# Reordering the per-engine programs of a two-layer attention and convolution kernel, with whole K and Q items and other transfer orders

**Trace summary.** How to read it: one execution, slowest core, us unless ns; L and a number is a source line. 1 busy time by engine, 2 the same in 40 slices (tenths; PEclk the granted TensorE clock), 3 DMA queues, 4 the chain that set the end, 5 groups by cost and what they waited for, 6 DMA issues and landing times.

```text
span 228.1 us, 9122 instructions
## 1 busy us (share of the span) xinstructions
PE 192.3 (84%) x4022; PEld 138.2 (61%) x4022; DVE 171.3 (75%) x461; ACT 110.0 (48%) x193; POOL 65.1 (29%) x68
## 2 busy tenths in 40 slices
PE   7686798899996997999998998987889739657883
PEld 5452546777674887547777894476768505546830
DVE  3535994899988487899979778989978786584652
ACT  2235556278676253394694414647532093533620
POOL 9899300036700000069300002490000068400000
PEclk9979999999999799999999999999999985988999
DMA  4915503132032023002032320020000000100002
GB/s 146 321 65 168 116 1 58 37 115 76 3 48 50 0 96 92 5 6 91 9 50 46 130 61 3 3 99 3 0 3 0 7 0 24 73 0 3 3 3 92
DMA packets 9079, 12.01 MB, mean 53 GB/s; under 512 B 1616, under 2 KB 5968, under 8 KB 9040
## 3 DMA queue, kind: packets, MB, share of 16 engines
q1 hardware_dynamic: 7952, 10.64, 16.0%
q10 hardware_dynamic: 1088, 0.79, 1.3%
HBM read 5.14 MB, written 4.19 MB: 41 GB/s over the span
## 4 chain that ended last, share of the span: by engine, by line
issue 47%; PE 17%; POOL 16%; DVE 11%; POOLq 5%; ACT 2%; DVEq 0%; ACTq 0%
PE bank L675 4%; PE bank L689 4%; PE bank L738 3%; POOL v_slots L1768 3%; POOL k_slots L1752 3%; POOL enh L1813 2%; DVE ahead L1462 2%; PE bank L598 1%; POOLq L1799 1%; POOLq L1804 1%; POOLq L1812 1%; POOL x2T L1803 1%; POOL up_d L1800 1%; PE bank L711 1%; POOL tapsel L1773 1%
## 5 line engine op out<-in xcount | busy, mean ns | idle before, releaser
L1798 POOL TENSOR_TENSOR x2T<-x2p 128x512 f32<-128x512 f32 x4 | 5.4, 1350 | 118.9 <-ACT x2p L1036 118.9
L1428 DVE TENSOR_TENSOR planes<-x2p 128x1088 f32<-128x1088 f32 x16 | 24.3, 1566 | 1.4 <-ACT x2p L1036 1.4
L1092 ACT ACTIVATE x2T<-bank 102x512 f32<-102x512 f32 x32 | 18.2, 595 | 11.9 <-PE bank L647 11.9
L689 PE MATMUL bank<-planes,x2T 102*32 102x32 f32 x1024 | 16.6, 235 | 5.7 <-issue 4.8
L675 PE MATMUL bank<-wT,tapsel 36*102 36x128 f32 x256 | 18.6, 279 | 1.5 <-issue 0.8
L647 PE MATMUL bank<-par,x2p 128*102 128x128 f32 x128 | 18.6, 283 | 1.2 <-DVE x_all L1566 0.6
L689 PEld LDWEIGHTS bank<-planes,x2T 102*32 102x32 f32 x1024 | 15.3, 126 | 6.7 <-issue 5.4
L538 PE MATMUL bank<-k_slots,q_half 128*32 128x128 f32 x512 | 18.1, 285 | 0.0
L1103 ACT ACTIVATE planes<-bank 102x512 f32<-102x512 f32 x16 | 9.6, 598 | 17.7 <-PE bank L675 17.7
L675 PEld LDWEIGHTS bank<-wT,tapsel 36*102 36x102 f32 x256 | 15.6, 164 | 3.8 <-issue 2.2
L565 PE MATMUL bank<-v_slots,probsT 128*32 128x128 f32 x512 | 17.3, 275 | 0.6 <-DMA v_slots<-v_mem 0.4
(11 more groups left out here) (160 smaller groups left out, 397.2 us busy)
## 6 DMA issues: line engine op xcount, KB each, us to landing
v_mem<-v_sb SPq DMA_DIRECT2D x4, 512.0 KB, 3.2
v_slots<-v_mem SPq DMA_DIRECT2D x28, 64.0 KB, 2.5
x_all<-in_x SPq DMA_DIRECT2D x3, 512.0 KB, 7.6
out<-x_all SPq DMA_DIRECT2D x3, 512.0 KB, 2.9
k_slots<-k_sb SPq DMA_DIRECT2D x18, 64.0 KB, 2.4
k_slots<-k_sb SPq DMA_DIRECT2D x24, 32.0 KB, 2.0
out<-x_all SPq DMA_DIRECT2D x2, 256.0 KB, 2.0
par<-in_par SPq DMA_DIRECT2D x1, 337.0 KB
```

Of the source, the lines that this page charges most:

```text
L689: ins = pe.matmul(ps_agg[n][i * C:(i + 1) * C, r * W:(r + 1) * W], x2T[0:REACH, at:at + C], band_v[0:REACH, row // R8, row % R8, i, :], st ...
L1092: act.activation(x2T[0:REACH, b * BANK:(b + 1) * BANK], ps_xT[b % 2][0:REACH, :], ACT.Copy) \
L1428: dve.tensor_tensor(plane(q), x2p[:, PW:PW + ROWS], x2p[:, PW + shift:PW + shift + ROWS], ALU.mult) \
```

**Timings so far.**

| What | us |
|---|---|
| Median of 3 runs (lowest to highest) | 230.73 (229.61 to 231.6) |
| The profiled execution's own time | 229.84 |
| Its span in the trace | 228.1 |
| TensorE (PE) busy | 192.3, 84% |
| VectorE (DVE) busy | 171.3, 75% |
| ScalarE (ACT) busy | 110.0, 48% |
| GpSimd (POOL) busy | 65.1, 29% |
| The 50 matmuls that run the clock up | 1.26 to 9.44 |

**Task.**

```python
def _L0_conv_ref(x, Wq, bq, Wk, bk, Wv, bv, Bbias):      # 4 heads, windows of 16 pixels
    xr = jnp.transpose(x, (0, 2, 3, 1)).reshape(B, nW, WINDOW, C)
    q = xr @ Wq.T + bq
    k = xr @ Wk.T + bk
    v = xr @ Wv.T + bv
    ...
    scores = jnp.einsum('bnhqd,bnhkd->bnhqk', Q, K) * scale + Bbias
    probs = jax.nn.softmax(scores, axis=-1)
    out = jnp.einsum('bnhqk,bnhkd->bnhqd', probs, V)
    ...
def _L1_conv_ref(x, gamma, beta, w1, b1, w2, b2):
    counts = _connection_counts(x)      # from |x - upsampled(downsampled x)|, between its least and its greatest value
    k = jnp.clip(counts.astype(jnp.int32), None, K2)
    ...
    sim = jnp.einsum('bchw,bcjhw->bjhw', xn, pn)          # 9 neighbours
    ...
    sel = (rank < k).astype(x.dtype)
    w = jnp.exp(sim_sorted) * sel
    w = w / (w.sum(axis=1, keepdims=True) + 1e-08)
    output = jnp.einsum('bcjhw,bjhw->bchw', patches_sorted, w)
    ...
    enhanced = output + nx
    h = jax.nn.relu(jnp.einsum('bchw,oc->bohw', enhanced, w1) + b1[None, :, None, None])
    ffn = jnp.einsum('bchw,oc->bohw', h, w2) + b2[None, :, None, None]
    return enhanced + ffn
...
x = x + _L0_conv_ref(_gn(x), ...)
x = x + _L1_conv_ref(_gn(x), ...)
```

**Change tried.** SyncE waits for the first parameters before it starts the loads of groups 1 to 3 and of the other parameters. K's and Q's projections, once two items each, become whole items. SyncE's program is cut into parts with an order of their own; V's store no longer waits for the values of the group before, though its spreading does, and each result is stored in two halves. The lists of TensorE, ScalarE and VectorE are reordered all through; the cut below keeps the first group's lists and two later places. 48 matmuls run the clock up instead of 50. What each item computes stays as it was.

```diff
-WARM = 50
+WARM = 48
...
                 sp.dma_start(par[i * C:(i + 1) * C, 0:SOON], by_image(par_d, i, 0, SOON)).then_inc(s_soon, 16)
+            sp.wait_ge(s_soon, 16 * SOON_PARTS)
             for g in range(1, G):
                 sp.dma_start(x_all[:, g * T:(g + 1) * T], images_of(x_d, g)).then_inc(s_xin[g], 16)
...
-            def step(ga, gs, gf):
-                if ga == 0:
+            def load_k(g):
+                if g == 0:
                     sp.wait_ge(s_zk, 1)
                     sp.wait_ge(s_k, 1)
                     for a in range(0, LABELS, 2):
                         first_half(sp, a)
-                    sp.wait_ge(s_vc, 2)
-                    sp.dma_start(v_mem, v_sb[:, :]).then_inc(s_vmem, 16)
-                    sp.wait_ge(s_k, 2)
-                    for a in range(LABELS):
-                        rows, over = slice(a * CL, (a + 1) * CL), (a + 2) % LABELS * T + BANK
+                    return
+                sp.wait_ge(s_k, 2 * g + 2)
+                for a in range(LABELS):
+                    rows = slice(a * CL, (a + 1) * CL)
+                    if a < LABELS - 2:
+                        sp.dma_start(bass.AP(k_slots[:, :].tensor, a * (CL * LABELS * T + T),
+                                             [[LABELS * T, CL], [2 * T + BANK, 2], [1, BANK]]),
+                                     k_sb[rows, :].rearrange("p (n t) -> p n t", n=2)).then_inc(s_kslots, 16)
+                    else:
+                        over = (a + 2 - LABELS) * T + BANK
+                        sp.dma_start(k_slots[rows, a * T:a * T + BANK], k_sb[rows, 0:BANK]).then_inc(s_kslots, 16)
                         sp.dma_start(k_slots[rows, over:over + BANK], k_sb[rows, BANK:T]).then_inc(s_kslots, 16)
+
+            def second_k_half():
+                sp.wait_ge(s_k, 2)
+                for a in range(LABELS):
+                    rows, over = slice(a * CL, (a + 1) * CL), (a + 2) % LABELS * T + BANK
+                    sp.dma_start(k_slots[rows, over:over + BANK], k_sb[rows, BANK:T]).then_inc(s_kslots, 16)
+
+            def store_v(g):
+                sp.wait_ge(s_vc, 2 * g + 2)
+                sp.dma_start(v_mem, v_sb[:, :]).then_inc(s_vmem, 16)
+
+            def load_v(g):
+                if g == 0:
                     sp.wait_ge(s_zv, 1)
-                    sp.wait_ge(s_vmem, 16)
-                    for a in range(0, LABELS, 2):
-                        spread_values(sp, a)
-                elif ga is not None:
-                    sp.wait_ge(s_k, 2 * ga + 2)
-                    for a in range(LABELS):
-                        rows = slice(a * CL, (a + 1) * CL)
-                        if a < LABELS - 2:
-                            sp.dma_start(bass.AP(k_slots[:, :].tensor, a * (CL * LABELS * T + T),
-                                                 [[LABELS * T, CL], [2 * T + BANK, 2], [1, BANK]]),
-                                         k_sb[rows, :].rearrange("p (n t) -> p n t", n=2)).then_inc(s_kslots, 16)
-                        else:
-                            over = (a + 2 - LABELS) * T + BANK
-                            sp.dma_start(k_slots[rows, a * T:a * T + BANK], k_sb[rows, 0:BANK]).then_inc(s_kslots, 16)
-                            sp.dma_start(k_slots[rows, over:over + BANK], k_sb[rows, BANK:T]).then_inc(s_kslots, 16)
-                    sp.wait_ge(s_vc, 2 * ga + 2)
-                    sp.wait_ge(s_pv, NB * ga)
-                    sp.dma_start(v_mem, v_sb[:, :]).then_inc(s_vmem, 16)
-                    sp.wait_ge(s_vmem, 16 * (ga + 1))
-                    for a in range(LABELS):
-                        spread_values(sp, a)
-                if gf is not None:
-                    if gf < G - 1:
-                        sp.wait_ge(s_fin, 2 * gf + 2)
-                        sp.dma_start(images_of(out_d, gf), xg(gf)).then_inc(s_out, 16)
-                    else:
-                        for n in range(2):
-                            sp.wait_ge(s_fin, 2 * gf + n + 1)
-                            sp.dma_start(images_of(out_d, gf)[:, n * BANK:(n + 1) * BANK], xg(gf, n * BANK, BANK)) \
-                              .then_inc(s_out, 16)
-
-            pipeline(sp, step)
-            sp.wait_ge(s_out, 16 * (G + 1))
+                after(sp, s_pv, g, NB, 0)
+                sp.wait_ge(s_vmem, 16 * (g + 1))
+                for a in range(0, LABELS, 2 if g == 0 else 1):
+                    spread_values(sp, a)
+
+            def store_result(g, n):
+                sp.wait_ge(s_fin, 2 * g + n + 1)
+                sp.dma_start(images_of(out_d, g)[:, n * BANK:(n + 1) * BANK], xg(g, n * BANK, BANK)).then_inc(s_out, 16)
+
+            load_k(0)
+            store_v(0)
+            second_k_half()
+            load_v(0)
+            load_k(1)
+            store_v(1)
+            load_v(1)
+            load_k(2)
+            store_v(2)
+            load_v(2)
+            load_k(3)
+            store_v(3)
+            store_result(0, 0)
+            load_v(3)
+            store_result(0, 1)
+            store_result(1, 0)
+            store_result(1, 1)
+            store_result(2, 0)
+            store_result(2, 1)
+            store_result(3, 0)
+            store_result(3, 1)
+            sp.wait_ge(s_out, 16 * 2 * G)
...
-            def project_k(g, n):
-                pe.wait_ge(s_xh, n + 1 if g == 0 else g + 2)
-                if n == 0:
-                    after(pe, s_sub, g, NB, -1)
-                else:
-                    after(pe, s_pTc, g, NB, -1)
-                for i in range(NI):
-                    own, at = slice(i * C, (i + 1) * C), (i - n) % NI * C
-                    ins = pe.matmul(ps_kq[n][at:at + C, :], wk_n[own, own], xh[own, n * BANK:(n + 1) * BANK],
-                                    start=True, stop=True)
-                ins.then_inc(s_proj, 1)
-
-            def project_q(g, n):
-                pe.wait_ge(s_k, 2 * g + n + 1)
-                for i in range(NI):
-                    own, at = slice(i * C, (i + 1) * C), (i - n) % NI * C
-                    ins = pe.matmul(ps_kq[n][at:at + C, :], wq_n[own, own], xh[own, n * BANK:(n + 1) * BANK],
-                                    start=True, stop=True)
-                ins.then_inc(s_proj, 1)
+            def project_k(g):
+                for n in range(2):
+                    if n == 0 or g == 0:
+                        pe.wait_ge(s_xh, n + 1 if g == 0 else g + 2)
+                    if n == 0:
+                        after(pe, s_sub, g, NB, -1)
+                    else:
+                        after(pe, s_pTc, g, NB, -1)
+                    for i in range(NI):
+                        own, at = slice(i * C, (i + 1) * C), (i - n) % NI * C
+                        ins = pe.matmul(ps_kq[n][at:at + C, :], wk_n[own, own], xh[own, n * BANK:(n + 1) * BANK],
+                                        start=True, stop=True)
+                    ins.then_inc(s_proj, 1)
+
+            def project_q(g):
+                for n in range(2):
+                    pe.wait_ge(s_k, 2 * g + n + 1)
+                    for i in range(NI):
+                        own, at = slice(i * C, (i + 1) * C), (i - n) % NI * C
+                        ins = pe.matmul(ps_kq[n][at:at + C, :], wq_n[own, own], xh[own, n * BANK:(n + 1) * BANK],
+                                        start=True, stop=True)
+                    ins.then_inc(s_proj, 1)
...
                     if g == 0:
+                        pe.wait_ge(s_cast, 4)
                         pe.wait_ge(s_bias3, 1)
...
-            project_k(0, 0)
+            project_k(0)
             project_v(0, 0)
             project_v(0, 1)
-            project_k(0, 1)
-            project_q(0, 0)
-            project_q(0, 1)
-            fold_beta()
+            project_q(0)
             scores(0, 0)
             scores(0, 1)
+            fold_beta()
             probs_to_keys(0, 0)
+            probs_to_keys(0, 1)
             scores(0, 2)
-            probs_to_keys(0, 1)
             scores(0, 3)
             values(0, 0)
-            project_k(1, 0)
             probs_to_keys(0, 2)
+            project_k(1)
             values(0, 1)
-            project_k(1, 1)
-            project_q(1, 0)
-            project_q(1, 1)
+            project_q(1)
+            values(0, 2)
             attn_to_channels(0, 0)
-            values(0, 2)
             probs_to_keys(0, 3, 1)
...
-            probs_to_keys(3, 0)
+            values(2, 3)
             make_band(1, 3)
             attn_to_channels(2, 3)
             aggregate(1, 0)
             aggregate(1, 1)
+            scores(3, 0)
+            ffn_hidden(1, 3, 0)
             scores(3, 1)
-            ffn_hidden(1, 3, 0)
+            ffn_hidden(1, 3, 1)
             scores(3, 2)
-            ffn_hidden(1, 3, 1)
+            probs_to_keys(3, 0)
+            ffn_out(1, 0)
+            channel_sums(2, slice(0, 3))
+            ffn_out(1, 1)
             scores(3, 3)
-            ffn_out(1, 0)
-            ffn_out(1, 1)
```

(259 more changed lines are left out.)

36 lines of the change are left out of this document (15 added, 21 removed).

**Effect.** Slower: a run takes 2.8% more time than it did.

The changed kernel took 235.01 us (median of 4 runs, 233.49 to 236.49) beside 230.17 us for the kernel before in the same comparison. The ratio is 1.0275, with a 95% interval of 1.0217 to 1.0334: slower. A second comparison gave 1.025 (1.0148 to 1.0353). The forecast was 227.0 us.

What follows compares the result with a forecast made beforehand. The prediction took the first projection's wait for parameters, then a nearly full TensorE, as the limits. First scores 3.5 us earlier, later reordering zero: 230.7 - 3.5 = 227.2, taken as 227.0 us, between 221.5 and 231.5.

Steps and rivals of the forecast that it cites:

- the first parameters land near 6.5 to 7 us once the images are out of their way: Start of the kernel: with SyncE's new wait the first parameters should land near 6.5 to 7 us instead of 9.83.
- the gain at the first projection: Start: after ScalarE's 2.44 us of casts and normalisation the first projection should start at about 9.3 us, 3.0 us earlier.
- the rise to 333 GB/s: Start: transfers sank to 139 GB/s and rose again to 333, read as parameters sharing the rings with images not yet needed.
- perhaps some waiting: ScalarE's list: W2's reordering ahead of Q's copies waits for later-loaded parameters; about 0.6 us of work and perhaps some waiting.
- the first scores 3.5 us earlier: Group 0's first scores, at 21.25 us before, should come about 3.5 us earlier.
- The clock: TensorE has no idle gap behind the warm-up, after which its clock was 0.50; that gives back about 1 us of projections.
- what is won or lost at the start reaches the end: With two groups in flight TensorE is nearly full (28.27 of 30 us), so a head start should reach the end.
- the rest of the reordering: The later reordering of the items was put at zero, plus or minus 3 us.
- The tail: End of the kernel: the last group's chain was said to keep its steps.
- comparing before the extremes are spread: Last group's chain: it hides one turn through TensorE and shows another.
- The way to the other side that the forecast named: Group 3's scores move behind group 1's aggregation, its attention and tail come later: 234 us; slower by over 1% had 0.16.

**Why the prediction was wrong.**

**What made the kernel slower.** The main cause is SyncE's new wait for the first parameters. It holds back 2.1 MB of loads (images of groups 1 to 3 and later parameters), which then run while K, V and W2 need the transfer engines. With that line alone taken out of the changed kernel, the ratio to the kernel before fell from 1.0275 (1.0217 to 1.0334) to 0.9887 (0.9734 to 1.004). With that line alone added to the kernel before, it took 1.0164 times as long (1.0078 to 1.025), and the first scores moved from 21.25 to 23.74 us.

The change also moved ScalarE's reordering of W2 ahead of its copies of Q. With the line taken out and W2 moved back late, the changed kernel took 0.9896 of the time before (0.9842 to 0.9949). With only W2 moved back late it took 1.0086 (1.0016 to 1.0156). So with W2 late the line costs 1.6 to 1.9% by the ratios, 0.7 to 2.2% by the medians. W2's early place has a share of the 1.0275 that shows only together with the wait: without SyncE's wait, ScalarE waited 1.68 us for W2's parameters; with it, 5.55 us. By the ratios this share is about 4 us, by the medians between nothing and 1 us; the runs don't fix it closer.

**The step that failed first: the first parameters land near 6.5 to 7 us once the images are out of their way.** They landed at 8.51 instead of 9.83, so the gain at the first projection was 1.33 us and not 3.0. Even that did not come each time: a second trace of the same kernel has 9.11, and with the wait alone added to the kernel before they landed at 9.75. The forecast read the rise to 333 GB/s as contention. The trace of the kernel after shows that from 4 to 8 us, with nothing else large in flight, the parameters ran at 46 to 50 GB/s with a DMA share of 0.13 to 0.14. Two sixteenths are 0.125: these loads seem to use two of 16 engines, so that freedom from other traffic gave them little. Each takes 32 rows from two places of the source. The Trainium skill, "DMA: Bandwidth & Descriptors", section "Why a DMA increments its semaphore by 16 and not by 1", says that a transfer runs on the largest number of engines up to 16 that divides the slowest dimension of both sides; for a source of 2 x 16 rows that is two. The measured share agrees with that.

**The step that was missing: loads held back must run later, and they are in someone's way.** The forecast counted what the wait frees and put what it delays at nothing beyond "perhaps some waiting" for W2's parameters. It had the first scores 3.5 us earlier; they came 2.35 us later. Two things held them up. K's first half was started 2 us earlier than in the kernel before, and yet the last of it landed at 22.4 us instead of 21.2: its longest way from issue to landing rose from 4.0 to 7.3 us. And W2's parameters came only at 21.70 us, after ScalarE had waited 5.55 us for them, so that its first copies of Q ended near 23.5 us. With W2 moved back late, K's slots alone were in the way, filled at 23.2 us, and the first scores came 0.27 us earlier.

Both the volume and the shape of the delayed loads matter. With the same bytes, but with the four 32-row loads of the later parameters cut into eight of 16 rows, K's longest landing was 4.5 us, the first scores came at 21.47 us and the ratio was 1.0064 (0.998 to 1.0147). With those four loads whole, but with 1 MB of the images moved behind K's first half (and W2 late), it was 3.8 us. This fits transfers of K, spread over more engines, that stand behind what is queued on a few of them. The same page of the Trainium skill, in "Queues, rings and completion order", says that each engine takes its descriptors in ring order and that a transfer's semaphore write comes after that engine's earlier writes; the cut loads agree with it, though no run here looked into a single engine's queue.

**The clock was given the wrong sign.** The forecast had TensorE go without a gap from the warm-up into the projections, and gave 1 us for it. In the profile after that gap did shrink, from 2.82 us of waiting to 1.50, and the clock was 1.00 from 10 to 14 us instead of 0.50 from 12 to 14. A second trace of the same kernel had 2.23 us of waiting there and a clock of 0.55, so this gain is not a steady one. But a new gap of 6.3 us opened behind Q's projection, and the clock was at 0.50 (1.2 GHz) from 20 to 35 us: 1.94 us for a bank of scores instead of 1.08. With that gap filled by 36 idle matmuls, and the first scores at 23.62 us as without them, the second layer's input of group 0 came at 49.84 us instead of 53.62, and the whole kernel took 1.007 of the time before (0.9988 to 1.0152). Group 0's second-layer input was 6.9 us late in the changed kernel: 3.8 us of that are the clock, 2.4 us the later first scores, and 0.7 us a longer way from the scores to the input at the same clock.

**What held, and how far.** That what is won or lost at the start reaches the end held in part. Between the changed kernel and the one with the wait out and W2 late, 5.0 us at group 0's second-layer input were 5.8 us at the end of the span (231.7 against 225.9). But with the wait alone added to the kernel before, 4.1 us were 2.1 us at the end, and with W2 late, 4.0 us between the traces with and without the wait were 2.0. That the rest of the reordering is worth zero plus or minus 3 us held: it is worth about 1%, in the kernel's favour. Group 0's second-layer input comes 1.85 us later by it, and from there to group 1's it needs 44.0 us instead of 49.1. The tail is unchanged as a whole, 45.9 us from the last group's input to the end in both kernels; comparing before the extremes are spread was not run by itself.

**The way to the other side that the forecast named** was not the one that came, though its 234 us lies near the measured 235.01. Group 3's scores behind group 1's aggregation were to cost the tail; from group 2's second-layer input to group 3's it was 42.41 us with the new order, the wait out and W2 late, and 42.51 before. That the numbers are close is chance.

**What to carry to other kernels.**

Before a load is held back to free another, look at whether the first is really limited by the traffic (its rate and the DMA share while it is alone), and write down what will be in flight in the stretch to which the held one moves. At a start with two gates that end together, read each gate's own time: the profile names only one. And price an idle gap of TensorE together with the slower clock behind it, which here cost more (3.8 us) than the delay of the first scores (2.4 us).

**What the runs showed of the hardware.**

The 32-row loads from two places of the source ran at 46 to 50 GB/s with a DMA share of 0.13 to 0.14. In the changed kernel with the wait out and W2 late, the later ones show the same once the images are in; the rate, and the queue's packets, megabytes and share of 16 engines from 12 to 15 us:

```profile
DMA packets 64, 0.15 MB, mean 50 GB/s; under 512 B 5, under 2 KB 5, under 8 KB 64
...
q1 hardware_dynamic: 64, 0.15, 12.8%
```

In the changed kernel without SyncE's wait they had all been started by 8.7 us, and ScalarE still waited for them until 19.91 us. A few small loads of this shape can therefore be the last to land. With the wait, a wide transfer of K started about 3 us after the last of them landed 7.3 us after its start.
